# Node-and-edge graph kernel: one table of (p1, x) pairs instead of a table of h0 and a table of p1

### What is the reference?

```python
def _rgcn_layer(h, src, dst, et, W, SW, b, activate, residual):
    xw = jnp.einsum('nc,rco->rno', h, W)
    agg = jax.ops.segment_sum(xw[et, src], dst, num_segments=N)
    out = h @ SW + agg
    if residual: out = out + h
    if activate: out = jax.nn.relu(out)
    return out + b

def _graph_conv(h, edge_fea, src, dst, inv_sqrt_deg, W, b, residual, act):
    agg = jax.ops.segment_sum(h[src] + edge_fea, dst, num_segments=N)
    rst = (agg @ W + b) * inv_sqrt_deg
    if residual: rst = rst + h
    return jax.nn.relu(rst) if act else rst

h = relu(layernorm(x))
h = _rgcn_layer(h, src, dst, edge_type, w1, sw1, b1, True, True)
x = x + _rgcn_layer(h, src, dst, edge_type, w2, sw2, b2, False, False)
h = relu(layernorm(x))
h = _graph_conv(h, edge_attr, src, dst, inv_sqrt_deg, W0, g0, True, True)
h = _graph_conv(h, edge_attr, src, dst, inv_sqrt_deg, W1, g1, True, True)
return x + _graph_conv(h, edge_attr, src, dst, inv_sqrt_deg, W2, g2, False, False)
```

### What does the change do?

`px_table` replaces `h0_table` and `p1_table`: a row holds p1 and x of a node side by side. In the dense stage x is loaded into the second halves of a ring of pairs (4 groups ahead, 18 deep), p1 is written into the first halves, and one store per group writes both; h0 is no longer stored. The first relational stage gathers x[src] and norms it there (statistics on VectorE, root and relu on ScalarE, as the second stage does for its output), gathers the pair of dst, and stores pairs to the slots. The second relational stage loads its own slots' pairs in order and has one gather of features per tile. Of the 196 reads of `row_of_node`, 165 stay in the dense stage and 31 go to the first 31 tiles of the second relational stage; the columns made from them are computed there and no longer in the first convolution. Row numbers count in half rows. Dense and relational loops are unrolled, so the copies of indices into `idx_now` go, as do the separate wait instructions (`wait_apart`), and stages end without the drain of GpSimd, with a barrier of semaphores only.

The diff, cut to its core (the functions `relational_first` and `relational_second` replace `relational`; what is left out of them follows the old function's instructions):

```diff
+WIDE = 4 * U
+EARLY_GETS = 165
...
+AHEAD = 4
+XRING = DRING + AHEAD
...
-        self.h0_table = dram("h0_table", [NP, P])
-        self.p1_table = dram("p1_table", [NP + EP, P])
+        self.px_table = dram("px_table", [NP + EP, 2 * P])
...
-        self.nc.all_engine_barrier()
+        self.nc.all_engine_barrier(sem_only=True)
...
-            block = ctx.enter_context(nc.Block())
+            block = ctx.enter_context(nc.Block(no_gpsimd_drain=True))
...
-            with ExitStack() as rel:
-                self.dst_bc = rel.enter_context(nc.sbuf_tensor("dst_bc", [P, EP], F32))
-                self.relational(1)
-                self.relational(2)
+            self.relational_first()
+            self.relational_second()
...
+                def load(g):
+                    wait_for(sp, x2_set, g - XRING + 1)
+                    wait_for(sp, px_stored[g % XRING], 16 * (g // XRING))
+                    sp.dma_start(x[:, g % XRING, :, P:2 * P], tiles(node_rows(self.ins["x"], g))).then_inc(x_loaded[g % XRING], 16)
+
+                for g in range(AHEAD):
+                    load(g)
...
-                        wait_apart(sp, x2_set, g - DRING + 1)
-                        sp.dma_start(x[:, j % DRING, :, :].rearrange("p k c -> p (k c)"),
-                                     node_rows(self.ins["x"], g)).then_inc(x_loaded[j % DRING], 16)
+                        load(g)
+                    g = at(it, j, T2)
+                    if g is not None:
+                        wait_for(sp, p1_out_set, g + 1)
+                        sp.dma_start(node_rows(self.px_table, g), x[:, g % XRING, :, :].rearrange("p k c -> p (k c)")
+                                     ).then_inc(px_stored[g % XRING], 16)
                     for skew, ready, ring, stored, table in (
-                            (T1, h0_set, h0, h0_stored, self.h0_table),
-                            (T2, p1_out_set, p1_out, p1_stored, self.p1_table),
...
-                turns(sp, DTURNS, DRING, step, DRAIN)
+                for t in range(D + DRAIN):
+                    step(t // DRING, t % DRING)
...
-                            last = nc.scalar.activation(h0[:, b, k * P:(k + 1) * P], x[:, s, k, :], ACT.Relu,
+                            last = nc.scalar.activation(h0[:, b, k * P:(k + 1) * P], x[:, s, k, P:2 * P], ACT.Relu,
...
-                        wait_for(act, t2_done, g - 6)
-                        wait_for(act, p1_stored[(j - H1) % 7], 16 * used(it, j, H1, 7))
-                        nc.scalar.activation(p1_out[:, (j - H1) % 7, :], p1[(j - H1) % 2][:, :], ACT.Copy).then_inc(p1_out_set, 1)
+                        nc.scalar.activation(x[:, g % XRING, :, 0:P], tiles(p1[(j - H1) % 2][:, :]), ACT.Copy).then_inc(p1_out_set, 1)
...
-                for n in range(TILES):
+                for n in range(EARLY_GETS):
                     wait_for(pool, slots_got[n % RING], 16 * (n // RING))
                     pool.indirect_dma_start(self.state_idx[:, n:n + 1], None, self.row_of_node[:, :],
                                             bass.IndirectOffsetOnAxis(ap=src_c[:, n:n + 1], axis=0)).then_inc(slots_got[n % RING], 16)
                 for r in range(RING):
-                    pool.wait_ge(slots_got[r], 16 * TURNS)
-
...
+            @block.gpsimd
+            def _(pool):
+                for n in range(TILES):
+                    r = n % RING
+                    wait_for(pool, h0_set, n - RING + 1)
+                    pool.indirect_dma_start(src_x[:, r, :], None, self.ins["x"][:, :],
+                                            bass.IndirectOffsetOnAxis(ap=self.ends_idx[:, n, 0:1], axis=0)).then_inc(src_got[r], 16)
+                    wait_for(pool, h_set, n - RING + 1)
+                    wait_for(pool, pair_stored[n // U % 4], 16 * (n // WIDE))
+                    pool.indirect_dma_start(pair[:, n % WIDE, :], None, self.px_table[0:NP, :],
+                                            bass.IndirectOffsetOnAxis(ap=self.ends_idx[:, n, 1:2], axis=0)).then_inc(dst_got[r], 16)
+
...
+                def store(g):
+                    sp.wait_ge(h_set, U * g + U)
+                    sp.dma_start(self.px_table[NP + g * (U * P):NP + (g + 1) * (U * P), :].rearrange("(p k) c -> p (k c)", k=U),
+                                 group(pair, g, WIDE).rearrange("p k c -> p (k c)")).then_inc(pair_stored[g % 4], 16)
...
+                        own = pair[:, n % WIDE, 0:P]
+                        v.wait_ge(agg_done, n + 1)
+                        v.wait_ge(dst_got[n % RING], 16 * (n // RING) + 16)
+                        nc.vector.tensor_tensor(own, a_ps[n % 2][:, 0:P], own, ALU.add).then_inc(h_set, 1)
...
+                        v.wait_ge(src_got[m % RING], 16 * (m // RING) + 16)
+                        nc.vector.bn_stats(stats[:, m % U, :], src_x[:, m % RING, :]).then_inc(stats_set, 1)
...
+                        act.wait_ge(shift_set, n + 1)
+                        wait_for(act, t_done, n - U + 1)
+                        nc.scalar.activation(src_h[:, n % U, :], src_x[:, b, :], ACT.Relu, bias=shift[:, b:b + 1],
+                                             scale=rstd[:, b:b + 1]).then_inc(h0_set, 1)
...
+            half_rows = self.px_table.rearrange("r (h c) -> (r h) c", h=2)
...
+                for n in range(TILES):
+                    k = n - EARLY_GETS
+                    wait_for(pool, t_done, n - RING + 1)
+                    if k >= 0:
+                        pool.wait_ge(late_got[k % RING], 16 * (k // RING) + 16)
+                    pool.indirect_dma_start(src_p[:, n % RING, :], None, half_rows,
+                                            bass.IndirectOffsetOnAxis(ap=self.state_idx[:, n:n + 1], axis=0)).then_inc(src_got[n % RING], 16)
+                    if n < LATE:
+                        wait_for(pool, late_got[n % RING], 16 * (n // RING))
+                        pool.indirect_dma_start(self.state_idx[:, EARLY_GETS + n:EARLY_GETS + n + 1], None, self.row_of_node[:, :],
+                                                bass.IndirectOffsetOnAxis(ap=self.ends_idx[:, EARLY_GETS + n, 0:1], axis=0)
+                                                ).then_inc(late_got[n % RING], 16)
...
+                    wait_for(sp, x_set, U * (g - 3))
+                    sp.dma_start(group(pair, g, WIDE).rearrange("p k c -> p (k c)"),
+                                 self.px_table[NP + g * (U * P):NP + (g + 1) * (U * P), :].rearrange("(p k) c -> p (k c)", k=U)
+                                 ).then_inc(own_loaded[g % 4], 16)
...
+                    if t == COLUMNS:
+
+                        for r in range(RING):
+                            v.wait_ge(late_got[r], 16 * ((LATE - 1 - r) // RING + 1))
+                        nc.vector.tensor_scalar(is_slot[:, :], self.state_idx[:, :], float(2 * NP), None, ALU.is_ge)
+                        nc.vector.tensor_scalar(row_f[:, :], self.state_idx[:, :], 0.5, None, ALU.mult).then_inc(pick, 1)
+                        v.wait_ge(pick, 1)
+                        nc.vector.tensor_copy(self.row_idx[:, :], row_f[:, :])
+                        nc.vector.tensor_scalar(slot_f[:, :], row_f[:, :], SKIP - float(NP), None, ALU.add).then_inc(pick, 1)
+                        v.wait_ge(pick, 2)
+                        nc.vector.scalar_tensor_tensor(out=self.slot_idx[:, :], in0=is_slot[:, :], scalar=-SKIP, in1=slot_f[:, :],
+                                                       op0=ALU.mult, op1=ALU.add)
...
+                        nc.vector.tensor_tensor(out_x[:, n % RING, :], a_ps[n % 2][:, 0:P], pair[:, n % WIDE, P:2 * P],
+                                                ALU.add).then_inc(x_set, 1)
...
+                        rows = group(pair, g, WIDE)[:, :, P:2 * P]
+                        nc.vector.tensor_tensor(rows, rows, self.b2[:, None, :].broadcast_to([P, U, P]), ALU.add).then_inc(xb_set, 1)
...
-            idx = self.state_idx if layer == 3 else self.slot_idx
+            idx = self.row_idx if layer == 3 else self.slot_idx
```

More of the change, by code:

```diff
@@ L418, in step @@
                         last.then_inc(mv2_set, 1)
-                turns(v, DTURNS, DRING, step, DRAIN)
+                for t in range(D + DRAIN):
+                    step(t // DRING, t % DRING)
                 v.wait_ge(line_loaded, 2 * 16)
@@ L566, in step @@
                         last.then_inc(p2_done, 1)
-                turns(pe, DTURNS, DRING, step, DRAIN)
+                for t in range(D + DRAIN):
+                    step(t // DRING, t % DRING)
                 pe.wait_ge(firsts_set, 1)
@@ L651, in relational @@
             shift = sb("shift", [P, RING])
[L652 to L658, removed]
@@ new lines, in relational_first, with at @@
+            t_done, masked_set, y_done, odd_set, msg_set, same_set, agg_done, carry_set, h_set = (
+                sem("t_done"), sem("masked"), sem("y_done"), sem("odd"), sem("msg"), sem("same"),
+                sem("agg_done"), sem("carry"), sem("h"))
+            ctx.callback(self.free, sems)
```

(205 more changed lines are left out.)

433 lines of the change are left out of this document (209 added, 224 removed).

### Where does the old version spend its time?

One profiled execution on the slowest core, in us unless ns is written; L12 is line 12 of the kernel. 1 busy time (PEld: TensorE's weight loads), 2 busy tenths in 40 slices (PEclk: granted clock), 3 DMA queues, 4 the chain that ended last, 5 costly groups with the idle time before them and its releaser, 6 DMA issues. The chain is left out here.

```text
span 2678.2 us, 48188 instructions
## 1 busy us (share of the span) xinstructions
PE 1846.9 (69%) x9807; PEld 1542.2 (58%) x9807; DVE 1722.4 (64%) x6274; ACT 1185.3 (44%) x3751; POOL 1991.7 (74%) x1974
## 2 busy tenths in 40 slices
PE   5776889269888887999999956555656544444343
PEld 4665677257777775888888845554555432323232
DVE  6886999446666665898998966666666633333332
ACT  6887999311111112777887834443334411010100
POOL 7777777767777775777777757776777677777777
PEclk9999999689999998999999976766666655555555
DMA  9999888334444433445544446665455432222221
GB/s 219 265 263 219 298 302 298 113 115 136 130 133 134 130 126 106 133 155 162 162 155 150 153 152 204 204 204 157 148 157 163 143 87 77 77 77 77 76 77 49
DMA packets 268515, 414.01 MB, mean 155 GB/s; under 512 B 53504, under 2 KB 141342, under 8 KB 268372
## 3 DMA queue, kind: packets, MB, share of 16 engines
q1 hardware_dynamic: 200226, 324.80, 39.0%
q0 software_dynamic: 62784, 85.13, 12.2%
q10 hardware_dynamic: 5362, 2.57, 0.5%
HBM read 250.01 MB, written 180.46 MB: 161 GB/s over the span
## 5 line engine op out<-in xcount | busy, mean ns | idle before, releaser
L946 PE MATMUL r_y_ps<-w,r_ht_masked 128*128 128x256 f32 x3136 | 751.6, 383 | 0.0
L1164 PE MATMUL c_t_ps<-ident,state 128*128 128x128 f32 x588 | 250.2, 425 | 556.4 <-DMA state<-h_table,slot_idx 433.1
L1111 DVE TENSOR_TENSOR_SCAN c_agg_t<-joins,c_agg_t,c_t_ps 128x128 f32<-128x128 uint8 x585 | 277.9, 475 | 525.8 <-PE c_t_ps L1166 520.8
L946 PEld LDWEIGHTS r_y_ps<-w,r_ht_masked 128*128 128x128 f32 x3136 | 572.5, 193 | 63.1 <-issue 0.2
L1047 POOL DMA_INDIRECT state<-h_table,slot_idx x392 | 421.1, 1074 | 139.4 <-issue 93.3
L1164 PEld LDWEIGHTS c_t_ps<-ident,state 128*128 128x128 f32 x588 | 113.1, 192 | 643.7 <-DMA state<-h_table,slot_idx 509.0
L1144 ACT ACTIVATE c_shift<-gb,isd_col 128x128 f32<-128x128 f32 x588 | 179.9, 386 | 447.1 <-DVE c_res L1119 437.5
L1173 PE MATMUL c_p_ps<-gw,c_agg_t 128*128 128x128 f32 x1176 | 344.6, 394 | 6.1 <-DVE c_out_h L1129 6.0
L889 ACT ACTIVATE r_odd<-r_y_ps,odd_col 128x128 f32<-128x128 f32 x392 | 143.9, 367 | 416.8 <-PE r_y_ps L946 415.1
L1173 PEld LDWEIGHTS c_p_ps<-gw,c_agg_t 128*128 128x128 f32 x1176 | 293.9, 307 | 12.2 <-DVE c_agg_t L1111 8.5
L778 DVE SCALAR_TENSOR_TENSOR r_msg<-r_a_ps,join_col,r_msg 128x128 f32<-128x128 f32 x390 | 136.1, 349 | 224.6 <-PE r_a_ps L939 220.0
(11 more groups left out here) (117 smaller groups left out, 4019.8 us busy)
## 6 DMA issues: line engine op xcount, KB each, us to landing
h_table<-h_ring SPq DMA_DIRECT2D x196, 256.0 KB, 4.5
c_edge<-in_edge SPq DMA_DIRECT2D x84, 448.0 KB
x_ring<-in_x SPq DMA_DIRECT2D x98, 256.0 KB
p_table<-p_out_ring SPq DMA_DIRECT2D x98, 256.0 KB
result<-res_ring SPq DMA_DIRECT2D x98, 256.0 KB
r_pair_bc<-pairs SPq DMA_DIRECT2D x56, 448.0 KB
c_res<-h_table SPq DMA_DIRECT2D x56, 448.0 KB
h_table<-c_out_h SPq DMA_DIRECT2D x56, 448.0 KB
```

The lines of the kernel that those rows point to most:

```text
L946: last = nc.tensor.matmul(y_ps[s][:, 0:2 * P], ht_masked[:, (j - Y) % 7, q, :], w[:, 2 * q:2 * q + 2, :].rearrange("c r o -> c (r o)"), st ...
L1111: nc.vector.tensor_tensor_scan(along(agg_t[:, s, :], n), along(self.joins[:, n * P:(n + 1) * P], n), along(t_ps[s][:, 0:P], n), agg_t[:, p ...
L1164: nc.tensor.matmul(t_ps[s][:, 0:P], state[:, n, :], self.ident[:, :], start=True, stop=False, is_transpose=True)
```

### How fast was the old version?

| | before |
|---|---|
| median of three executions | 2677.77 us (2676.6 to 2678.57) |
| profiled execution, its own time | 2679.91 us |
| its span in the profile | 2678.2 us |
| PE (TensorE matmul) busy | 1846.9 us (69%) |
| POOL (GpSimd) busy | 1991.7 us (74%) |
| DVE (VectorE) busy | 1722.4 us (64%) |
| ACT (ScalarE) busy | 1185.3 us (44%) |
| DMA moved | 414.01 MB, mean 155 GB/s |

### What happened to the run time?

The kernel now needs 2.4% less time.

The changed kernel takes 2612.41 us (median of four executions, 2608.31 to 2615.49) against 2677.18 us before (four executions run beside it): 0.9757 of the time, 95% interval 0.9741 to 0.9772, or 64.8 us less. The spans of the two profiled executions are 2610.8 and 2678.2 us, 67.4 apart.

What follows compares the result with a forecast made beforehand. Each stage has its own limit: dense work, GpSimd's gathers in the first relational stage, TensorE in the second. Gains of 32 - 3 + 25 + 10 = 64 us gave about 2613 us, between 2575 and 2650.

Steps and rivals of the forecast that it cites:

- The dense stage ends with GpSimd's slot reads: Dense stage before the change: GpSimd ends last, its slot reads running from 273.7 to 531.4 us, 1.32 us apart.
- That the node work would end it once 31 reads are gone: Dense stage: GpSimd ends near 491 us, dense work closes it near 508 instead of 544.9, gaining 37 us, 32 kept.
- The 5 us kept back: Dense stage: of 37 us gain only 32 expected to stay, because x now lands in 512-byte pieces.
- The first relational stage stays at 2.50 us a tile: First relational stage: GpSimd's two gathers a tile remain and pace it at 2.50 us, so nothing is won.
- its tail: End of the first relational stage: a longer tail may cost 3 us.
- the half microsecond estimated: First relational stage: moved statistics add about half a microsecond to VectorE's 1.61 us a tile, still under 2.5.
- The rival that would have made the kernel slower: First relational stage: norm before matmuls makes VectorE's waits pace 2.95 us a tile, costing 88 us; chance of slower 0.05.
- In the second relational stage TensorE is the next limit: Second relational stage: pace goes from GpSimd's 2.52 to TensorE's 2.39 us a tile, 25 us over 196 tiles.
- Lighter stage ends give 10 us beside the dense stage: Other five stage ends: lighter barriers may give 2 us each, 10 us as an estimate.

### Why the prediction came out, and which of its steps did not

The prediction said 2613 us and the kernel took 2612.4, 64.8 us less than before (ratio 0.9757, interval 0.9741 to 0.9772). The cause of the gain is GpSimd's work in series. Three parts of the change were put back on the chip: with all 196 slot reads in the dense stage again the kernel took 34.4 us more, with the drain of GpSimd and the full barrier at the stage ends again 14.4 us more, and with a second gather per tile in the second relational stage, on top of the slot reads put back, another 36.6 us. They sum to 85.4 us, and two losses stand against them. The first relational stage grew by 6.2 us, and the second, with both gathers put back in the new code, took 529.2 us, 12.5 more than the old stage's 516.7. What is left is 66.7, where 64.8 was measured. Adding them up takes it that the drain acts apart from the other two, which no run tried.

- **The dense stage ends with GpSimd's slot reads: right. That the node work would end it once 31 reads are gone: wrong, and the term was too small.** The prediction had GpSimd end near 491 us without 31 reads and the node work behind it, with its last issue at 499.61, close the stage near 508 (5 us after 499.61 would be 504.6; its sum slips there), and kept 32 of the 37 us. The next stage's first gather came at 497.8 us, 47.1 earlier than before. The step that failed was to hold the node work where it was: its last issue came at 461.12 us, and at 473 to 488 in four variants of the changed kernel with the same dense node code, so GpSimd, ending at 493.87, still set the end. With all 196 reads put back the next stage's first gather came at 539.3 us, though the node work's last issue came at 473.36. The 5 us kept back because x is loaded in pieces of 512 bytes did not come either: in the stretch 200 to 300 us the DMA engines moved 313 GB/s instead of 249, and 279 to 301 in the four variants. In the packet records of that stretch the loads of 512 bytes took 27 ns in the median (19.0 GB/s an engine), the stores of 2 KB 84 ns (24.4) and the new stores of pairs, 4 KB long, 159 ns (25.8); before, all packets of the node rows were 2 KB long. The Trainium skill, "DMA: Bandwidth & Descriptors", section Specifications, puts the least transfer at line rate at 512 bytes; in this trace the 512-byte packets stayed behind the longer ones, and the stage was faster all the same.
- **The first relational stage stays at 2.50 us a tile: right; its tail was mis-sized.** The first and last gather by source are 488.3 us apart over 195 steps, 2.504 us, against 2.502 before. The statistics moved there raised VectorE's busy time from 1.61 to 1.91 us a tile (351.66 us of 460), below the half microsecond estimated. From the last of these gathers to the next stage's first gather it took 23.7 us instead of 17.9, so the longer tail cost 5.8 us, not 3. The row is now normed before it is transposed: the last tile's transpose started 9.7 us after its gather instead of 3.8. The rival that would have made the kernel slower, VectorE's waits at 2.95 us a tile, did not come; no row or run shows where a pace of 2.95 would arise.
- **In the second relational stage TensorE is the next limit, so the gain is a tenth of a microsecond a tile and not the half that the gathers suggest: right; its price was too high.** Predicted were 25 us, measured 17.4. In the steady part the tiles are 2.39 us apart as forecast. But in the first 31 tiles GpSimd again issues two instructions a tile, the gather and a moved slot read, and those tiles are 2.53 us apart, where the sum took 2.39 for all 196: with the reads in the dense stage this stage took 491.4 us, 25.3 less than the old one, and the reads cost the other 7.9. That TensorE is the limit was shown by taking two of its instructions per tile away (the product of the slots' own rows with `sw2`): the steady pace fell to 2.19 us and the kernel took 2582.3 us.
- **Lighter stage ends give 10 us beside the dense stage: near in the total, wrong in how it is spread.** The prediction put 2 us at each of the five other ends, an estimate with no row behind it. The convolutions took 9.1 us less in all. With the drain and the full barrier put back the kernel took 14.4 us more, 8.5 of it up to the first gather after the dense stage (3.0 of these in the slot reads, ahead of any stage end) and 6.1 in the convolutions, none at the ends of the relational stages. Where the other 3.0 us of the convolutions come from was not tried.

So the total rests on errors that cancel, and that it came within 1 us is luck: about 15 us too little for the dense stage, 8 us too much for the second relational stage, 3 us too little loss in the first, and a little too much at the stage ends.

How GpSimd's rows are to be read: its record of an indirect DMA is 0.94 us long, but the 31 reads moved to the second relational stage landed 2.3 to 4.9 us after their issue (median 2.4). The Trainium skill, "Perfetto Trace Analysis", section "DMA Instruction — SWDGE (GPSIMD)", says that the record ends when the descriptors are written and not when the data have moved; this trace agrees as far as the data land after the record's end. What counts against a stage that GpSimd paces is the 0.94 us and the 0.30 us to the next record.

### What carries over to other kernels?

Where one engine issues all gathers in series, count its instructions stage by stage and price each at the spacing seen in the trace (here 1.25 us where nothing held it up, whether it fetched single numbers, 512-byte rows or pairs of rows; over the whole dense stage the slot reads came 1.32 to 1.35 us apart): a row made wider so that one gather does the work of two is then nearly free on that engine. The gain of a gather less ends at the next engine's pace, which can be read beforehand from two neighbouring tiles in which nothing waits. An instruction moved out of one stage is paid again in the next wherever it puts back the limit that was just taken away there, so its price belongs in both sums.

### What was not expected of the hardware?

- GpSimd's records are as long for pairs of rows as for single ones: 949 ns mean for 1 KB a row against 945 for 512 bytes in the first relational stage of the changed kernel. The width of a gathered row did not show in the time to issue it.
- The last issue of the dense stage's node work came at 461.12 us in the changed kernel and at 473.36 (all slot reads put back), 472.86 (drain and full barrier put back), 487.85 (slot reads and a second gather put back) and 481.69 (one product of the second relational stage left out), with the same dense node code; the start of GpSimd's last slot read moved far less (492.9 to 495.9 us where there were 165). In the stretch 200 to 300 us the DMA engines were busy throughout in all of them and in the kernel before (mean share 1.01 to 1.04), and the two kernels with the earliest and the latest end, 461.12 and 499.61 us, moved the most and the least there, 313 and 249 GB/s. The bytes of a group of nodes are the same before and after (1280 KB by the issue lists). What sets the rate, and which part of the change raised it, was not tried; since the node work ended before GpSimd in all of them, it did not set the time.
